# A reciprocal on one partition, moved from VectorE to ScalarE as Ln and Exp, in an eight-core layer kernel

## The diff under test

The in-place reciprocal and the copy to bf16 on VectorE become two activations on ScalarE: the natural logarithm in place, and the exponential of its negative, written as bf16 into `a_z`. The scale of -1 is read from a constant in SBUF. The addition of the small constant before them, the spreading matmul and all that follows stay.

```diff
                 p.op("vector", (lambda e, psn=psn: e.tensor_scalar_add(
                     a_rS[0:1, :], psn[64:65, :], EPS_ATTN)),
                     reads=(kn,), writes=("rS",))
-                p.op("vector", (lambda e: e.reciprocal(
-                    a_rS[0:1, :], a_rS[0:1, :])), reads=("rS",), writes=("rS",),
-                    sync_out=True)
-                p.op("vector", (lambda e, tsl=tsl: e.tensor_copy(
-                    a_z[0:1, tsl], a_rS[0:1, :])), reads=("rS",), writes=("z",))
+                p.op("scalar", (lambda e: e.activation(
+                    a_rS[0:1, :], a_rS[0:1, :], AF.Ln)),
+                    reads=("rS",), writes=("rS",))
+                p.op("scalar", (lambda e, tsl=tsl: e.activation(
+                    a_z[0:1, tsl], a_rS[0:1, :], AF.Exp,
+                    scale=s_cst[0:1, C_NEG1:C_NEG1 + 1])),
+                    reads=("rS", "cst"), writes=("z",))
                 psz, kz = take_ps()
                 p.op("tensor", (lambda e, psz=psz, tsl=tsl: e.matmul(
                     psz[0:64, :], s_ones[0:1, 0:64], a_z[0:1, tsl],
```

## What the kernel has to compute

```python
x = x + 0.5 * ffn(layernorm(x))          # router, top 2 of 8 experts, and a shared expert
x = x + attn(layernorm(x))               # 16 heads of 64 channels, 256 features
x = x + 0.5 * ffn(layernorm(x))
# inside attn, with no softmax over tokens:
q_f = elu(einsum('bhnd,hdf->bhnf', q, proj)) + 1.0
k_f = elu(einsum('bhnd,hdf->bhnf', k, proj)) + 1.0
kv = einsum('bhnf,bhnd->bhfd', k_f, v)
attn = einsum('bhnf,bhfd->bhnd', q_f, kv)
k_sum = sum(k_f, axis=2)
z = 1.0 / (einsum('bhnf,bhf->bhn', q_f, k_sum) + EPS_ATTN)
attn = attn * z[..., None]
# then: output projection, layer norm, an MLP with gelu, layer norm
```

## The kernel as it stood

| | before |
|---|---|
| time, median of 2 runs | 5396.44 us (5391.82 to 5401.07) |
| the profiled execution: its time | 5397.96 us |
| the profiled execution: span of the slowest core | 5396.4 us |
| TensorE (PE) busy | 3890.7 us, 72% |
| VectorE (DVE) busy | 2116.2 us, 39% |
| ScalarE (ACT) busy | 897.5 us, 17% |
| reciprocal, L757 | 64 times, 213.8 us busy, 4% of the span on the chain that ended last |
| TensorE idle ahead of the spreading matmul, L763 | 337.9 us in 64 waits, all for `a_z` |
| mean granted TensorE clock, the slowest core | 0.815 of full speed |

### Profiler output for the unedited kernel

The page is one execution under the profiler, slowest core; times in us unless marked ns, Lnnn a source line. Parts: engine busy times, 40 slices in busy tenths (PEclk is TensorE's granted clock), DMA queues, the critical chain, the costliest instruction groups (busy, mean ns, idle before and its releaser), DMA issues.

```text
span 5396.4 us, 58745 instructions; the slowest of 8 cores (5375.2 to 5396.4 us)
## 1 busy us (share of the span) xinstructions
PE 3890.7 (72%) x16808; PEld 1656.2 (31%) x16808; DVE 2116.2 (39%) x3612; ACT 897.5 (17%) x1439; POOL 127.1 (2%) x168
## 2 busy tenths in 40 slices
PE   2698999899755444454544567777755899899989
PEld 0143444344312122121212213333211344344434
DVE  3533333332344454534444453333375333333312
ACT  0111111112112213122222111111100111111111
POOL 0000000000000000000000000000000000000000
PEclk7799999999856666565656768888856999999999
DMA  5003030221010000000000026655411021303021
GB/s 126 1 1 63 8 56 16 47 45 19 1 26 6 4 9 9 0 9 9 6 3 6 3 40 99 97 94 94 78 32 32 1 40 24 63 1 63 16 47 63
DMA packets 115721, 182.78 MB, mean 34 GB/s; under 512 B 20596, under 2 KB 54438, under 8 KB 113360
## 3 DMA queue, kind: packets, MB, share of 16 engines
q0 software_dynamic: 113104, 162.26, 18.6%
q1 hardware_dynamic: 2304, 16.78, 0.8%
HBM read 328.48 MB, written 8.39 MB: 62 GB/s over the span
## 4 chain that ended last, share of the span: by engine, by line
PE 62%; DVE 15%; DMA 12%; issue 6%; ACT 4%; DVEq 1%; ACTq 0%; POOLq 0%
PE PS L626 20%; PE PS L590 19%; PE PS L661 7%; PE PS L860 5%; DMA u_mw<-w2T 5%; DVE a_rS L757 4%; DMA u_w2e<-w2all 3%; DMA u_w1e<-w1all 3%; PE PS L847 2%; DVE a_elu L694 1%; ACT a_elu L686 1%; PE PT L730 1%; ACT a_elu L682 1%; PE PS L495 1%; DVE Yc L465 1%
## 5 line engine op out<-in xcount | busy, mean ns | idle before, releaser
L590 PE MATMUL PS<-Yc,u_w1e 128*128 128x512 bf16 x5120 | 1148.9, 387 | 107.7 <-DMA u_w1e<-w1all 104.9
L626 PE MATMUL PS<-a_gm,u_w2e 128*128 128x512 bf16 x5120 | 1111.6, 379 | 0.0
L590 PEld LDWEIGHTS PS<-Yc,u_w1e 128*128 128x128 bf16 x5120 | 508.1, 99 | 742.5 <-issue 180.9
L626 PEld LDWEIGHTS PS<-a_gm,u_w2e 128*128 128x128 bf16 x5120 | 501.3, 98 | 603.7
L595 ACT ACTIVATE u_hF<-PS 128x512 bf16<-128x512 f32 x512 | 305.7, 597 | 1547.5 <-PE PS L590 916.5
L632 DVE TENSOR_TENSOR Xc<-Xc,PS 128x512 f32<-128x512 f32 x320 | 220.2, 688 | 846.0 <-PE PS L626 846.0
L860 PE MATMUL PS<-a_hM,u_mw 128*128 128x512 bf16 x1024 | 289.1, 452 | 178.0 <-DMA u_mw<-w2T 177.0
L599 DVE TENSOR_TENSOR a_gm<-u_hF,a_mb 128x512 bf16<-128x512 bf16 x512 | 217.8, 425 | 508.2 <-ACT u_hF L595 508.0
L661 PE MATMUL PS<-Yc,u_qkvw 128*64 128x512 bf16 x1536 | 368.9, 406 | 20.9 <-DMA u_qkvw<-wqkvh 20.9
L763 PE MATMUL PS<-a_z,s_ones 1*64 1x512 bf16 x64 | 38.4, 600 | 337.9 <-DVE a_z L760 337.9
L702 DVE SCALAR_TENSOR_TENSOR u_qf<-PS,a_elu 128x512 bf16<-128x512 f32 x128 | 88.6, 692 | 491.3 <-ACT a_elu L686 400.8
(11 more groups left out here) (128 smaller groups left out, 2624.3 us busy)
## 6 DMA issues: line engine op xcount, KB each, us to landing
u_w1e<-w1all POOLq DMA_DIRECT2D x20, 2048.0 KB, 15.2
u_w2e<-w2all POOLq DMA_DIRECT2D x20, 2048.0 KB, 15.0
u_mw<-w1T POOLq DMA_DIRECT2D x32, 1024.0 KB, 8.3
u_mw<-w2T POOLq DMA_DIRECT2D x32, 1024.0 KB, 8.2
Xc<-x SPq DMA_DIRECT2D x8, 1024.0 KB, 5.4
o<-Xc SPq DMA_DIRECT2D x8, 1024.0 KB, 3.9
u_qkvw<-wqkvh POOLq DMA_DIRECT2D x16, 384.0 KB, 5.2
a_wout<-woutT POOLq DMA_DIRECT2D x1, 2048.0 KB, 14.4
```

Of the source, the lines that this page charges most:

```text
L590: tsl=tsl: en.matmul(ps[:], u_w1e[b][:, kk, fc * 128:(fc + 1) * 128], Y[kk][:, tsl], start=(kk == 0), stop=(kk == NCH - 1))),
L626: first=first: en.matmul(ps[:], u_w2e[b][:, fc, c * 128:(c + 1) * 128], a_gm[:, sub * 8 + fc, :], start=first, stop=(sub == 1 and fc == 7))),
```

## On the chip

The edit saved 2.7% of the run time.

The changed kernel takes 0.9732 of the time of the kernel before, with a 95% interval of 0.9719 to 0.9746. In microseconds that is a median of 5248.9 us (5244.67 to 5256.02, 5 runs) against 5393.2 us before (5390.61 to 5401.07, 6 runs): 144 us less, faster by 2.7%. In other runs the cores of one die or both had a lower granted clock and took longer, and all comparisons here leave such runs, or such dies, out.

What follows compares the result with a forecast made beforehand. The prediction took a chain of waits, with no engine at its peak, to set the pace: 2.27 us saved per block, 145 us over 64 blocks, 5396 - 145 = 5251 us. It predicted 5250 us, range 5222 to 5278 us.

Steps and rivals of the forecast that it cites:

- all 64 waits lie on the path: Four attention blocks per head: in-order TensorE waits out the whole wait for the inverted row, 64 times, with nothing hiding it.
- The sum of one block: From addition to spreading matmul: 0.69 + 0.15 + 0.72 + 0.09 + 0.72 + 0.15 = 2.52 us against 4.79, saving 2.27 us.
- no table is reloaded: ScalarE in the attention heads: no load between Ln and Exp, and none from the feature maps' Relu and Exp.
- strongest objection: In each block, Ln and Exp need different tables: two 1.28 us loads, 2.56 us against 2.27 saved, kernel 5415 us.
- the clock might rise sooner in the projections: Projections behind the blocks: shorter pauses might raise the clock sooner from 0.50, adding a little gain; lowers the range's lower end.

## Review

### Why the prediction was right, and where its steps were off

The main cause of the measured outcome is the wait of TensorE for one row of 512 numbers, the inverted denominators of a token block, ahead of the matmul that spreads this row over 64 partitions. Before the change the row was worked out by a reciprocal (3.34 us) and a cast (0.41 us) on VectorE; after it, by Ln (0.63 us) and Exp (0.72 us) on ScalarE. TensorE issues in order and waits for this row 64 times, and its idle time ahead of the spreading matmul fell from 337.9 to 192.0 us. That is 146 us, and the kernel became 144 us faster.

**That all 64 waits lie on the path** was right. The forecast said that TensorE, which does nothing else meanwhile, waits out every tenth of a microsecond of this chain. With Ln left out of the changed kernel, the wait fell by another 48.7 us, 64 times the 0.76 us that left the chain. With VectorE's reciprocals put back where nothing waits for them, VectorE was busy for 2088.6 us again and the kernel still took 5248.12 and 5248.95 us. So the gain comes from the length of the chain and not from the load taken off VectorE.

**The sum of one block** came out nearly exact, and that was partly luck, as errors of its terms cancelled. The forecast had 2.52 us from the addition of the small constant to the spreading matmul, 2.27 us less than the 4.79 us before, with Ln and Exp at the 0.72 us that each takes in the layer norm. In the third block of a head the trace of the kernel after has 2.42 us: Ln takes 0.63 us, the handoff to ScalarE 0.10 and not 0.15 us, and Exp starts 0.14 and not 0.09 us behind Ln. The layer norm's Ln reads its bias from SBUF and this one does not. The Trainium skill's page "ScalarE: Activation LUTs", section "What ACT_TABLE_LOAD costs", puts such an operand at about 93 ns, and the two Ln agree: 720 ns with it, 628 ns without. Exp keeps its 720 ns, and its scale of -1 is read from SBUF: among the feature maps of the same trace an Exp with such a scale takes 722 ns and one without it 629 ns.

Two things that the forecast did not have took the advantage back. In the fourth block of a head the matmul comes 0.36 to 0.45 us after Exp and not 0.15 us, because two waits for VectorE that had been met long before stand behind the wait for ScalarE; with their order changed the gap became 0.14 us. So the mean over the 64 blocks is 2.47 us, which saves 2.32 us. And in three of the four blocks VectorE takes up the spreading matmul's result 0.77 us after its start, where it had been 0.71 us before; on the mean that and the step behind it cost 0.05 us. What is left is 2.27 us, and TensorE's wait shows (337.9 - 192.0) / 64 = 2.28 us, against the forecast's 2.27. The single terms were off by up to 0.09 us, in both directions.

**That no table is reloaded** was right. A table load fetches ScalarE the tables of a group of functions. The changed kernel has three of them, as the kernel before, and none in the 16 attention heads, where the change acts. The forecast's strongest objection was that Ln and Exp might need different tables, with two loads in each block; its mechanism was right too. With Gelu, a function of another table, in Ln's place each block made two loads of 1.28 us, TensorE's wait became 355 us, and the kernel took 5417.55 and 5420.61 us, where the objection had been priced at 5415 us, against 5393.2 us before the change. Had the two functions been in different tables, the change would have made the kernel slower.

**That the clock might rise sooner in the projections and add to the gain** was the step that missed: on the mean it rose later, and a little of the gain was lost. Behind the four blocks of a head TensorE goes on with the projections of the next head, 96 matmuls in a row. Over all heads they kept TensorE busy for 366.1 to 369.4 us on the eight cores before the change and for 370.1 to 372.1 us after it, 2.4 us more by the medians and 5.5 us more on core 1. On that core 169 of the 1536 matmuls started about 0.43 us after the one before them in the changed kernel, and 142 in the kernel before; nearly all others started after 0.22 us. The granted clock of two stretches of a head on core 3 shows the two levels. Before the change (stretch, length, busy us by engine, PEclk, DMA share, GB/s), blocks and then projections:

```profile
1612.40:1640.00 27.60, 6.55 (x13) 1.60 (x14) 22.82 (x20) 0.00 (x0) 0.00 (x0) 0.50 0.00 0
1640.00:1664.00 24.00, 24.00 (x101) 11.44 (x99) 0.41 (x1) 7.67 (x14) 0.00 (x0) 0.90 0.00 1
```

After the change, on the same core:

```profile
1608.00:1628.00 20.00, 7.50 (x22) 1.84 (x20) 7.57 (x12) 5.40 (x8) 0.00 (x0) 0.50 0.00 0
1628.00:1652.00 24.00, 24.00 (x102) 11.48 (x100) 0.86 (x2) 7.60 (x14) 0.00 (x0) 0.91 0.00 1
```

In both kernels the blocks go at 0.50, the lower level of 1.2 GHz, and the clock rises in the projections, when TensorE has nothing but dense work. Shorter pauses in the blocks changed neither. What varies is where in the projections it rises. The length of the pauses does not put the kernels in order: the projections took 376.3 to 379.5 us without Ln, where the pauses are shortest, 372.7 to 377.6 us with the cast alone removed, where they are hardly shorter than before the change, and 369.9 to 373.5 us with Gelu, where they are longest. These are single executions of eight cores each, and why the rise comes later in some of these kernels than in others stays open.

### What to carry to other kernels

Look for the place where the in-order engine waits for a small result of another engine, and count how often it is passed; each tenth of a microsecond off that chain is worth the count. Work off the chain may be worth nothing, as the 213 us of VectorE's reciprocals were here. On one partition with 512 elements the kind of the operation makes the price: a slow one (3.34 us for the reciprocal) may well be replaced by two fast ones on an idle engine (1.35 us for Ln and Exp), where both find their table already loaded; count the table loads in the trace before trusting that. When a matmul has to wait for several semaphores, let the one that is reached last stand last; here that took 3.7 us off 64 waits.

### What was not expected of the hardware

- The idle time of ScalarE did not hide a table load: with Gelu in the chain the load began when the addition had ended, after 3.11 us in which the engine stood idle, and cost its full 1.28 us each time. Whether a load placed ahead of the wait would be hidden was not tried.
- Two waits that had been met long before cost 0.2 to 0.3 us when they stood behind the deciding one (0.36 to 0.45 us from Exp to the matmul, 0.14 us with the order changed).
- The reciprocal takes the same 3.34 us with bf16 output as with f32 output, so the cast behind it could have been dropped for 32.4 us less waiting, of which 22 us showed in the kernel's time, in one run.
- The projections of 16 heads, the same 1536 matmuls in every kernel, took between 366.1 and 379.5 us of TensorE on the same core, as the granted clock rose earlier or later in them; differences of 10 us between two such kernels can come from that alone (13.4 us between the two ends).
